# The last query group's AV in two halves, and other products moved between scores

## The edit

From sequence 1 on, in groups 1 and 2, K units stand between scores and AVs. In group 2 of all sequences V2 and V3 are taken out and stand in group 3 between its scores. The AV of group 3 is cut by columns: AL, the left 256 query columns (tiles 12 and 13), stands between the scores and the transposes of tile 15; AR, the right 256, comes after them. The sequence's first K product waits for the sixth eviction of the down projection before, and the first scores wait for the eighth; before, the first K product waited for the eighth.

```diff
     if g < 3:
...
+        if s == 0:
+
+            steps = [("S", i), ("AV", 0), ("N", i), ("AV", 1),
+                     ("S", i + 1), ("AV", 2), ("N", i + 1), ("AV", 3), ("T", i), ("K", 0), ("K", 1),
+                     ("S", i + 2), ("T", i + 1), ("K", 2), ("K", 3), ("N", i + 2), ("Q", 0), ("Q", 1),
+                     ("S", i + 3), ("T", i + 2), ("Q", 2), ("Q", 3), ("V", 0), ("N", i + 3), ("V", 1)]
+        else:
+            steps = [("S", i), ("AV", 0), ("K", 0), ("N", i), ("AV", 1),
+                     ("S", i + 1), ("K", 1), ("AV", 2), ("N", i + 1), ("AV", 3), ("T", i), ("K", 2), ("K", 3),
+                     ("S", i + 2), ("T", i + 1), ("Q", 0), ("Q", 1), ("N", i + 2), ("Q", 2),
+                     ("S", i + 3), ("T", i + 2), ("Q", 3), ("V", 0), ("N", i + 3), ("V", 1)]
+
+        return steps + ([("V", 2), ("V", 3)] if g == 1 else []) + [("T", i + 3)]
     return [("S", i), ("AV", 0), ("N", i), ("AV", 1),
             ("S", i + 1), ("AV", 2), ("N", i + 1), ("AV", 3), ("T", i),
-            ("S", i + 2), ("T", i + 1), ("N", i + 2),
-            ("S", i + 3), ("T", i + 2), ("N", i + 3), ("T", i + 3)]
+            ("S", i + 2), ("T", i + 1), ("V", 2), ("N", i + 2), ("V", 3),
+            ("S", i + 3), ("T", i + 2), ("AL", 0), ("AL", 1), ("N", i + 3), ("AL", 2), ("AL", 3),
+            ("T", i + 3)]
...
-    return steps + [(3, "AV", n) for n in range(4)]
+    return steps + [(3, "AR", n) for n in range(4)]
...
                 if s:
-                    e.wait_ge(s_o, 2 * OB * s)
+
+                    e.wait_ge(s_o, 2 * OB * s - 2)
...
-                        if i:
+                        if n:
                             e.wait_ge(s_exp, i)
+                        elif s:
+                            e.wait_ge(s_o, 2 * OB * s)
...
+                            a0, a1 = {"AV": (0, 512), "AL": (0, 256), "AR": (256, 512)}[kind]
+                            tiles = 4 * g + a1 // 128
                             if n == 0:
-                                units_done(e, s * NU + UNIT[(g, "V", 3)])
-                                banks_done(e, p_bank(s, 4 * g + 3) + TBANKS[4 * g + 3])
-                            for jb in range(4 * g + 4):
-                                c0 = max(0, jb - 4 * g) * 128
-                                mm = e.matmul(bank[:, c0:512], v_tm(jb, n * 128, 128), p_t(jb, c0, 512 - c0),
-                                              start=(jb == 0), stop=(jb == 4 * g + 3))
+                                units_done(e, s * NU + UNIT[s][(g, "V", 3)])
+                                banks_done(e, p_bank(s, tiles - 1) + TBANKS[tiles - 1])
+                            for jb in range(tiles):
+                                c0 = max(a0, (jb - 4 * g) * 128)
+                                mm = e.matmul(bank[:, c0:a1], v_tm(jb, n * 128, 128), p_t(jb, c0, a1 - c0),
+                                              start=(jb == 0), stop=(jb == tiles - 1))
```

More of the change, by code:

```diff
@@ L27, with attention_steps @@
 DEQ = 1.0 / 127.0
-def attention_steps(g):
+def attention_steps(s, g):
     i = 4 * g
@@ L86, in sequence_steps @@
     for g in range(4):
-        for kind, n in attention_steps(g):
-            steps.append((g + 1 if kind in ("K", "V", "Q") else g - 1 if kind == "AV" else g, kind, n))
+        for kind, n in attention_steps(s, g):
+            of = 3 if g == 3 and kind == "V" else g + 1 if kind in ("K", "V", "Q") else g - 1 if kind == "AV" else g
+            steps.append((of, kind, n))
             if s == 0:
                 steps += [(0,) + x for x in FIRST.get((g, kind, n), [])]
-    return steps + [(3, "AV", n) for n in range(4)]
+    return steps + [(3, "AR", n) for n in range(4)]
 STEPS = [sequence_steps(s) for s in range(NSEQ)]
-UNITS = [s for s in STEPS[1] if s[1] in ("K", "V", "Q", "AV")]
-NU = len(UNITS)
-UNIT = {s: n for n, s in enumerate(UNITS)}
+KINDS = ("K", "V", "Q", "AV", "AL", "AR")
+UNITS = [[x for x in steps if x[1] in KINDS] for steps in STEPS]
+NU = len(UNITS[0])
+UNIT = [{x: n for n, x in enumerate(units)} for units in UNITS]
 TBANKS = [(i + 8) // 8 for i in range(NT)]
@@ L227, in build_nc, with unit_out @@
         s_st = [sem(f"st{i}") for i in range(3)]
+        def unit_out(g, kind, n):
+            if kind == "K":
+                return k_fm(n, g * 512, 512)
+            if kind == "V":
+                return v_tm(4 * g + n, 0, 512)
+            if kind == "Q":
+                return q_fm[:, (g % 2) * 2048 + n * 512: (g % 2) * 2048 + n * 512 + 512]
+            a = n * T + g * 512
+            if kind == "AV":
+                return av_fm[:, a: a + 512]
+            return av_fm[:, a: a + 256] if kind == "AL" else av_fm[:, a + 256: a + 512]
         def units_done(e, n):
@@ L306, in prog_tensor @@
                         jc = n // 4 + 1
-                        units_done(e, s * NU + UNIT[(g, "Q", 3)])
-                        units_done(e, s * NU + UNIT[(g, "K", 3)])
-                        if i:
+                        units_done(e, s * NU + UNIT[s][(g, "Q", 3)])
+                        units_done(e, s * NU + UNIT[s][(g, "K", 3)])
+                        if n:
                             e.wait_ge(s_exp, i)
+                        elif s:
+                            e.wait_ge(s_o, 2 * OB * s)
                         for ch in range(jc):
@@ L334, in prog_tensor @@
                         ln_transpose(n)
-                    elif kind in ("K", "Q", "V", "AV"):
+                    elif kind in KINDS:
                         b = nun % 2
@@ L340, in prog_tensor @@
                             banks_done(e, ln_bank(s * NT + 4 * g + 3) + 1)
-                        if kind != "AV" and g == 0 and s == 0 and n == 0:
+                        if kind in ("K", "Q", "V") and g == 0 and s == 0 and n == 0:
                             e.wait_ge(s_wq[("K", "Q", "V").index(kind)], 16)
                         bank = ps_u[:, b * 512: b * 512 + 512]
-                        if kind == "AV":
+                        if kind in ("AV", "AL", "AR"):
+                            a0, a1 = {"AV": (0, 512), "AL": (0, 256), "AR": (256, 512)}[kind]
+                            tiles = 4 * g + a1 // 128
                             if n == 0:
-                                units_done(e, s * NU + UNIT[(g, "V", 3)])
-                                banks_done(e, p_bank(s, 4 * g + 3) + TBANKS[4 * g + 3])
-                            for jb in range(4 * g + 4):
-                                c0 = max(0, jb - 4 * g) * 128
-                                mm = e.matmul(bank[:, c0:512], v_tm(jb, n * 128, 128), p_t(jb, c0, 512 - c0),
-                                              start=(jb == 0), stop=(jb == 4 * g + 3))
+                                units_done(e, s * NU + UNIT[s][(g, "V", 3)])
[4 more added lines that the diff above has]
+                                              start=(jb == 0), stop=(jb == tiles - 1))
                         for dc in range(DC):
@@ L492, in prog_scalar @@
                         ln_out(n)
-                    elif kind in ("K", "Q", "V", "AV"):
+                    elif kind in KINDS:
                         if nun % 2 == 0:
                             e.wait_ge(s_unit, nun + 1)
[L496 to L499, removed]
+                            dst = unit_out(g, kind, n)
+                            a0 = 256 if kind == "AR" else 0
+                            a1 = 256 if kind == "AL" else 512
+                            e.copy(dst, ps_u[:, 0 + a0: 0 + a1]).then_inc(s_ua, 1)
                         nun += 1
@@ L607, in prog_vector @@
                         ln_out(n)
-                    elif kind in ("K", "Q", "V", "AV"):
+                    elif kind in KINDS:
                         if nun % 2:
                             e.wait_ge(s_unit, nun + 1)
[L611 to L614, removed]
+                            dst = unit_out(g, kind, n)
+                            a0 = 256 if kind == "AR" else 0
+                            a1 = 256 if kind == "AL" else 512
+                            e.tensor_copy(dst, ps_u[:, 512 + a0: 512 + a1]).then_inc(s_uv, 1)
                         nun += 1
```

## The computation

```python
def attn(x):                                   # x: layer-normed, (32, 2048, 1024)
    q, k, v = split(x @ w_qkv.T, 3)            # inner width 512
    sim = causal(q @ k.T * 512 ** -0.5)
    return (softmax(sim) @ v) @ w_out.T + b_out
def ffn(x):                                    # int8 valued weights in int32, scale 1/127
    return (silu(x @ wg.T) * (x @ wu.T)) @ wd.T    # hidden width 3072
xn = layernorm(x)
out = x + attn(xn) + ffn(xn)
```

## Where the time went without the edit

| | |
|---|---|
| median of 3 runs | 3247.0 us (2895.65 to 3399.04) |
| the profiled execution | 2893.35 us, span 2891.8 us |
| TensorE matmuls busy | 2767.0 us (96%) |
| VectorE busy | 677.3 us (23%) |
| ScalarE busy | 517.3 us (18%) |
| granted TensorE clock, slowest core | 0.985 |
| waits of TensorE for a score buffer (L314) | 20.7 us |
| waits of TensorE for normalized rows (L329) | 18.4 us |
| waits of TensorE for gate weights (L391) | 21.8 us, once |

### One profiled run, no edit

The page is one execution under the profiler, slowest core; times in us unless marked ns, Lnnn a source line. Parts: engine busy times, 40 slices in busy tenths (PEclk is TensorE's granted clock), DMA queues, the critical chain, the costliest instruction groups (busy, mean ns, idle before and its releaser), DMA issues.

```text
span 2891.8 us, 34566 instructions; the slowest of 8 cores (2884.2 to 2891.8 us)
## 1 busy us (share of the span) xinstructions
PE 2767.0 (96%) x13664; PEld 1292.3 (45%) x13664; DVE 677.3 (23%) x981; ACT 517.3 (18%) x621; POOL 45.3 (2%) x92
## 2 busy tenths in 40 slices
PE   6886999999998999999999899999999989999998
PEld 3443444444444444444444444444444444444443
DVE  4532311111143331112124342111112421111111
ACT  3431110221133110022113211012212321101100
POOL 1000000000000000000000000000000000000000
PEclk9998999999999999999999999999999999999999
DMA  6997524343300462333410054334250003242422
GB/s 165 118 119 154 188 83 145 113 146 120 110 1 1 124 203 74 135 114 120 159 64 1 16 167 150 106 124 132 92 192 15 1 30 106 66 164 71 126 70 98
DMA packets 100779, 302.15 MB, mean 104 GB/s; under 512 B 11472, under 2 KB 11472, under 8 KB 99536
## 3 DMA queue, kind: packets, MB, share of 16 engines
q1 hardware_dynamic: 83952, 221.29, 24.1%
q0 software_dynamic: 10624, 56.63, 9.5%
q10 hardware_dynamic: 6048, 22.02, 2.4%
HBM read 289.41 MB, written 52.43 MB: 118 GB/s over the span
## 4 chain that ended last, share of the span: by engine, by line
PE 93%; issue 2%; DVE 1%; ACT 1%; another core or an unknown queue 1%; DMA 1%; SPq 0%; DVEq 0%; ACTq 0%; POOL 0%; POOLq 0%
PE ps_s L391 31%; PE ps_s L421 17%; PE ps_u L391 15%; PE ps_u L421 6%; PE ps_u L350 4%; PE ps_u L363 4%; PE ps_s L314 4%; PE ps_u L354 4%; PE ps_u L358 3%; PE ps_s L413 3%; PE ps_u L413 1%; PE ps_t L292 1%; PE ps_t L329 1%; DMA res<-x_in 1%
## 5 line engine op out<-in xcount | busy, mean ns | idle before, releaser
L421 PE MATMUL ps_s<-kv,wd_buf 128*128 128x512 bf16 x2304 | 505.1, 379 | 0.0
L391 PE MATMUL ps_s<-xn_fm,wg_buf 128*128 128x512 bf16 x2048 | 465.3, 380 | 22.0 <-DMA wg_buf<-scr_g 21.8
L391 PE MATMUL ps_s<-xn_fm,wu_buf 128*128 128x512 bf16 x2048 | 462.9, 379 | 0.0
L421 PEld LDWEIGHTS ps_s<-kv,wd_buf 128*128 128x128 bf16 x2304 | 225.5, 98 | 271.8
L508 ACT ACTIVATE sil_buf<-ps_s 128x1024 bf16<-128x1024 f32 x128 | 131.1, 1024 | 1119.2 <-PE ps_s L391 1119.2
L391 PEld LDWEIGHTS ps_s<-xn_fm,wg_buf 128*128 128x128 bf16 x2048 | 199.7, 98 | 260.0 <-issue 26.1
L391 PEld LDWEIGHTS ps_s<-xn_fm,wu_buf 128*128 128x128 bf16 x2048 | 200.4, 98 | 241.6
L622 DVE SCALAR_TENSOR_TENSOR kv<-ps_s,sil_buf 128x1024 bf16<-128x1024 f32 x128 | 156.7, 1225 | 562.9 <-PE ps_s L391 562.7
L391 PE MATMUL ps_u<-xn_fm,wg_buf 128*128 128x512 bf16 x1024 | 231.5, 379 | 0.0
L391 PE MATMUL ps_u<-xn_fm,wu_buf 128*128 128x512 bf16 x1024 | 231.5, 379 | 0.0
L643 DVE SCALAR_TENSOR_TENSOR res<-ps_s,bias,res 128x1024 f32<-128x1024 f32 x48 | 61.6, 1284 | 521.4 <-PE ps_s L421 521.4
(11 more groups left out here) (76 smaller groups left out, 1405.4 us busy)
## 6 DMA issues: line engine op xcount, KB each, us to landing
wg_buf<-scr_g SPq DMA_DIRECT2D x192, 256.0 KB, 2.9
wu_buf<-scr_u SPq DMA_DIRECT2D x192, 256.0 KB, 3.0
wd_buf<-scr_d SPq DMA_DIRECT2D x64, 768.0 KB, 4.4
res<-x_t SPq DMA_DIRECT2D x64, 512.0 KB, 4.0
out<-res POOLq DMA_DIRECT2D x64, 512.0 KB, 3.7
x_stage<-x_in SPq DMA_DIRECT2D x56, 512.0 KB, 4.2
x_stage<-x_in ACTq DMA_DIRECT2D x42, 512.0 KB, 3.4
scr_g<-w_gate POOLq DMA_DIRECT2D x6, 1024.0 KB, 66.4
```

Of the source, the lines that this page charges most:

```text
L391: mm = e.matmul(pair(j, th * 512, 512), buf[:, (hb % 4) * 1024 + dc * 128: (hb % 4) * 1024 + dc * 128 + 128], xn_fm[:, dc * T + t0: dc * T ...
L421: mm = e.matmul(pair(ob % 3, th * 512, 512), wd_buf[:, (n % 3) * H + hc * 128: (n % 3) * H + hc * 128 + 128], h_ap(hc, th * 512, 512), sta ...
```

## On the chip

Change in run time: -1.7%.

| | before | after |
|---|---|---|
| undisturbed runs | 2895.65, 2896.24 us, and one of 2918.88 us | four, 2848.88 to 2849.42 us |
| the profiled execution | 2893.35 us, span 2891.8 | 2849.13 us, span 2847.6 |
| TensorE matmuls busy | 2767.0 us | 2747.2 us |
| granted clock, slowest core | 0.985 | 0.992 |

The ratio after to before is 0.9833, 95% interval [0.9809, 0.9857].

The account below looks back on a forecast made before the run. TensorE, busy for 96% of the span, was taken as the bound. Last query group 34 us, narrower first wait 5 and K products 8 summed to 47 us: 2893 to about 2847 us, range 2830 to 2868.

Parts of the forecast that it names:

- clock term: Last query group: matmuls behind the pauses run at a lower granted clock; removing this saves 4.5 to 5.5 us per sequence.
- TensorE's two pauses in the last query group: Idle 3.41 us before tile 15's scores and 4.38 us before its transposes; filling them saves 6.5 us net per sequence.
- the group: Last query group of attention: idle time and clock together save 11 to 12 us per sequence, 34 us in three.
- A new wait of 1.3 us inside the halves: Left AV halves, last group: the first half's eviction stands behind ScalarE's exponential and a copy; some 1.3 us returns.
- The K order: K products between AVs take away score waits and most waits behind av_fm evictions: 8 us in three sequences.
- The score waits: Score waits left beside the 3.4 us pause: K products between AVs take about 1 us of them.
- the waits behind ScalarE's AV evictions: Waits of 2.2 us behind av_fm evictions: K products between AVs take most of them.
- The narrower first wait: First wait of each of three sequences: saves 1.4 us and its latency, 1.7 us each, 5 us in all.
- Sequence 0: Its attention gain buys nothing: gate weights arrive at 253.30 us whatever TensorE does, and the 21.79 us wait just grows.
- The route by which it was to end no faster: Halves' evictions delay transposes' copies, new waits keep the clock low through AV; some 2885 us, no separate chance given.

## Looking back

### Why the prediction came near in time and was wrong in the size of its clock term

The forecast was 2847 us, counted down from the profiled execution of 2893 us, not from the median of 3247.0; 2849 was measured. The forecast drop was 47 us; in a session where both kernels ran together it was 2893.3 - 2847.8 = 45.5 us, and in the first comparison, between 2896 and 2849, 47 us.

**The main cause is TensorE's two pauses in the last query group, with the slow clock behind them.** With that group alone put back to its old form the kernel took 2880 us, 32 us more than the changed one; nothing else comes near. Before, TensorE stood idle for 3.41 us before the scores of tile 15 and for 4.4 to 4.7 us before its transposes; after, V2 and V3 stand in the first pause and half of AV in the second, and 1.60 us is left. The idle time removed is 3.41 + 4.66 - 1.60 = 6.5 us, in the mean of 8 cores and sequences 1 to 3, of the 10.1 us that the group lost per sequence. The remaining 3.6 us is the clock: on the slowest core the granted clock in 918 to 924 us was 0.52, near 1.2 GHz, and it is 1.00 in all of this stretch now. With the second pause left in and only the first filled, the clock again stood at 0.50 after the pause, and the kernel took 2864.5 us. The Trainium skill's page TensorE: Matmul & The Clock Gate, in its part on the HAM clock gate, says that throttled is the array's default state and that activity releases it; the traces agree, with 0.50 after 4.68 us of idle time and 1.00 throughout once the pauses were filled.

**The step that failed is the size of the clock term in this group: 4.5 to 5.5 us per sequence were forecast, and it was 3.6 us.** With 6.5 us of idle time the group was taken for 11 to 12 us per sequence, 34 in all; it is worth 10.1, 30 in all. The mechanism was right. The idle time came out at 6.5 us, though by two errors that cancel: the second pause is 4.66 us in the mean and not 4.4, and 1.6 us came back and not 1.3. The clock term was read from one core and one sequence, the slowest of 24 (8 cores, 3 sequences): its 13 scores behind the first pause took 5.71 us where the mean is 4.30, and its AV 15.47 us where the mean is 14.27. The forecast's own two differences, 2.9 us in the scores and 3.1 us in AV, make 6.0 us, and it gave no reason for taking 4.5 to 5.5 of them. From the transposes of tile 11 to the FFN that core and sequence took 53.1 us, the longest of the 24 (shortest 50.1, mean 51.55); there the change did bring 11.7 us, on the mean 10.1. Nor is the term a fixed price: with the group alone put back, cores 0 to 3 lost 11.0 us per sequence, of which some 6.4 us was idle time and some 4.6 us the clock. How much of the work behind a pause ran slowly differs from core to core and from kernel to kernel; what decides it was not tested.

**A new wait of 1.3 us inside the halves was forecast, and 1.60 us came**, from the cause named: the first half's eviction stands on ScalarE behind the exponential of tile 15 and a copy.

**The K order was taken for 8 us and brought 10.** By the traces of the two kernels it is 2.1 us in group 1 and 1.3 in group 2, three times; with it alone undone the kernel took 2859.4 us, 12 more. The score waits gave 1.4 us per sequence where 1 was forecast, but the waits behind ScalarE's AV evictions, 2.2 us, of which most was to go, kept 0.9. Waits of 0.6 us each for evictions of other units, which the forecast did not count, went partly too.

**The narrower first wait was taken for 5 us and brought 4.7**, 2.08 to 0.50 us in each of three sequences. No version isolated it; the number is from the two traces.

**Sequence 0 was held to give nothing, and gave nothing.** Its attention ends 13 us sooner on core 5, and its FFN then waits 12.9 us for up weights and 22.3 for gate weights, where before it waited 21.8 once. With sequence 0 alone in the old order the kernel took 2846.8 us beside 2847.8, so the change of this sequence gains nothing. The loads that come late were issued at about 99 us, and on core 5 of both kernels the DMA engines are busy for 0.90 to 1.06 of each 10 us from 190 to 250 us: the weights' own arrival sets this point, not TensorE. The Trainium skill's page DMA: Bandwidth & Descriptors, section on queues, rings and completion order, says that an engine goes round its queues packet by packet; that would let the long casts of the weights hold such loads back, but no run here took the casts away.

So the terms measured are 30 + 10 + 5 = 45 us where 34 + 8 + 5 = 47 were forecast. The two misses had opposite signs, so that the total is nearer than its terms: in part that is luck. The route by which it was to end no faster, new waits that keep the clock low through AV, did not come up: pauses of 1.60 and 0.94 us left it at 1.00.

### What to carry to other kernels

Price a pause of the matmul engine as its idle time plus what the matmuls behind it lose to the clock, and read the second part as a mean over cores and repeats: here it was 3.6 us beside 6.5, and in the worst of 24 the stretch took 1.6 us over the mean. Work that is only half dependent on the last step (here AV's first 256 columns) can be cut off to fill the wait for that step, but its evictions should not stand behind the same exponential, which cost 1.6 us here. And before summing over repeats, look for a transfer whose arrival is fixed: a gain ahead of it is worth nothing.

### What the runs showed that was not expected

The clock's effect made the last stretch before the FFN vary from 50.1 to 53.1 us between cores and sequences; with the pauses filled it is 44.85 to 45.2 us everywhere. Filling pauses took away the spread too. The three shortest, 50.1 to 50.4 us, are those in which the scores behind the first pause ran at the full rate, 13 matmuls in 2.97 us, although the pause was 3.41 us there as everywhere: a pause of this length did not always slow what came behind it.

A pause need not be removed wholly: after 1.60 us idle, about 4 us of matmuls, and 0.94 us idle again, the granted clock was 1.00, while on the slowest core before it was 0.52 after 3.41 us, and with only the first pause filled it was 0.50 after 4.68 us.

The late weights of sequence 0 land anywhere from 248.7 to 257.8 us by core and run, and the changed kernel's mean over cores 0 to 3 was 255.9 us in one profile and 252.2 us in another. One profile of each kernel made this look like an effect of the change.
